# The last unit of the final stage run in two halves, and the offset rows of both attentions made for half of the queries

### What does this kernel compute?

```python
x = x + attention_0(layernorm(x))            # softmax(q k / 4) v, 16 heads of 16
x = x + experts(layernorm(x))                # top 2 of 8 experts, by Sinkhorn
# second attention: scores also get a bias table; its output is gated
gated = out @ w_gate + b_gate
a, g = jnp.split(gated, 2, axis=-1)
x = x + a * jax.nn.sigmoid(g)
# last part
x_q = jnp.clip(layernorm(x) / input_scale, -448, 448)
x_dq = x_q.astype(jnp.float8_e4m3fn).astype(x.dtype) * input_scale
x = x + jnp.einsum('bsi,oi->bso', x_dq, weight_fp8 * weight_scale) + bias
```

### What does the change do?

The offset rows are made by VectorE and ScalarE for the first 512 queries of slot 0 only. Four transfers instead of two, issued ahead of the other loads of that point, fill the second half of slot 0 and all of slot 1; the first scores of the second half wait for them. In the last stage, unit 7 is taken in two pieces of two tiles from the norming on, ScalarE moves unit 6 before it takes the step of unit 7, VectorE adds a unit before the exponents of the next in the last rounds, and each piece is stored by itself. Cut are hunks that only replace a unit by a piece.

```diff
@@ -1004,7 +1004,7 @@
     BY_POOL, THIRD_FROM, THIRD_TO = ((0, 1), (0, 3), (1, 5), (1, 7)), S - HALF + P, S + 3 * P
 
 
-    SHIFTED = (PAIR, PAIR, PAIR * DMA)
+    SHIFTED = (PAIR, PAIR, 2 * PAIR * DMA)
 
     PREPARING = ((0, 5), (0, 7), (1, 1), (1, 3))
 
@@ -1194,7 +1194,6 @@
         self.load(e, 0)
 
     def sync(self, e):
-        self.copy_rows(e)
         if self.tables is not None:
             self.load_third(e, 0)
         for w in self.work:
@@ -1317,8 +1316,8 @@
         s, pair = at % 2, int(w[0] == "score1")
         ps = self.buffer(w)
         self.wait_empty(e, w)
-        if half == 0 and kt == 0:
-            which = 2 if s else pair
+        if kt == 0 and at < 2:
+            which = 2 if at or half else pair
             e.wait_ge(self.m.shifted[which], self.SHIFTED[which] * (self.layer + 1))
         if half == 0 and kt == 0 and pair == 0:
             e.wait_ge(self.qk.loaded[s], DMA * self.qk.DMAS * (at // 2 + 1))
@@ -1392,8 +1391,8 @@
 
         for side in range(PAIR):
             at = side * HEAD_ROWS
-            row = self.qk.qa[at:at + 1, 0, pair, :].rearrange("p (n c) -> p n c", c=P).bitcast(FP32R)
-            yield row, repeat(self.m.ones[at:at + 1, :], BT), self.m.shift[at:at + 1, 0:1]
+            row = self.qk.qa[at:at + 1, 0, pair, 0:HALF].rearrange("p (n c) -> p n c", c=P).bitcast(FP32R)
+            yield row, repeat(self.m.ones[at:at + 1, :], HALF // P), self.m.shift[at:at + 1, 0:1]
 
     def copy_rows(self, e):
 
@@ -1402,7 +1401,10 @@
             e.wait_ge(self.m.shifted[which], self.SHIFTED[which] * (self.layer + 1))
         for side in range(PAIR):
             rows = self.qk.qa[side * HEAD_ROWS:side * HEAD_ROWS + 1, :, :, :]
-            e.dma_start(rows[:, 1, :, :], rows[:, 0, :, :]).then_inc(self.m.shifted[2], DMA)
+            made = rows[:, 0, :, 0:HALF]
+            e.dma_start(rows[:, 0, :, HALF:S], made).then_inc(self.m.shifted[2], DMA)
+            e.dma_start(rows[:, 1, :, :].rearrange("r i (h q) -> r (i h) q", h=2),
+                        repeat(made[:, 0, :], 2 * PAIR)).then_inc(self.m.shifted[2], DMA)
 
     def dve(self, e):
         steps = self.m.dve
@@ -2579,6 +2581,8 @@
     UNITS = NT // TILES
     W = TILES * P
     BEHIND = 3
+
+    PIECES = (*((u, 0, 4) for u in range(NT // 4 - 1)), (NT // 4 - 1, 0, 2), (NT // 4 - 1, 2, 4))
     LOW_ROW = 32
 
     LOADS = ((0, 1), (1, 4), (4, UNITS))
@@ -2605,13 +2609,14 @@
         n = self.UNITS
         order = []
         for u in range(n + self.BEHIND):
-            before = u - self.BEHIND
             for i, kind in enumerate(("xq", "out")):
                 if u < n:
                     order.append(("gate", u, i))
-                if before >= 0:
-                    order.append((kind, before))
+                order.extend((kind, piece) for piece in self.of_unit(u - self.BEHIND))
         return order
+
+    def of_unit(self, u):
+        return [i for i, piece in enumerate(self.PIECES) if piece[0] == u]
 
     def allocate_weights(self, sb):
 
@@ -2680,33 +2685,34 @@
         for i, (a, z) in enumerate(self.LOADS):
             e.dma_start(self.x[:, a:z, :, :],
                         self.x2_src[a:z, :, :, :].rearrange("u p t d -> p u t d")).then_inc(self.x_in[i], DMA)
-        for u in range(self.UNITS):
-            e.wait_ge(self.added, u + 1)
-            e.dma_start(self.out_dst[u, :, :, :], self.x[:, u, :, :]).then_inc(self.out_done, DMA)
-        e.wait_ge(self.out_done, DMA * self.UNITS)
+        for n, (u, a, z) in enumerate(self.PIECES):
+            e.wait_ge(self.added, n + 1)
+            e.dma_start(self.out_dst[u, :, a:z, :], self.x[:, u, a:z, :]).then_inc(self.out_done, DMA)
+        e.wait_ge(self.out_done, DMA * len(self.PIECES))
 
     def pe(self, e):
         self.wait_weights(e)
         self.wait_split(e)
         for job in self.pe_order():
-            kind, u = job[0], job[1]
+            kind, n = job[0], job[1]
             if kind == "gate":
                 self.gate_pe(e, job)
             elif kind == "xq":
-                e.wait_ge(self.rounded, u + 1)
-                self.turn(e, job, self.xn[:, u % self.BEHIND, :, :], self.xq_full)
+                e.wait_ge(self.rounded, n + 1)
+                self.turn(e, job)
             else:
-                e.wait_ge(self.xq_moved, u + 1)
+                e.wait_ge(self.xq_moved, n + 1)
                 self.product_pe(e, job)
 
-    def turn(self, e, job, src, full):
-        ps = self.m.wide(self.ring.slot(job))
+    def turn(self, e, job):
+        u, a, z = self.PIECES[job[1]]
+        ps, w = self.m.wide(self.ring.slot(job)), (z - a) * P
         self.ring.wait_empty(e, job)
         for c in range(DC):
-            for t in range(self.TILES):
-                tr = e.transpose(ps[:, c * self.W + t * P:c * self.W + (t + 1) * P], src[:, t, c * P:(c + 1) * P],
-                                 self.m.ident[:, :])
-        tr.then_inc(full, 1)
+            for t in range(a, z):
+                tr = e.transpose(ps[:, c * w + (t - a) * P:c * w + (t - a + 1) * P],
+                                 self.xn[:, u % self.BEHIND, t, c * P:(c + 1) * P], self.m.ident[:, :])
+        tr.then_inc(self.xq_full, 1)
 
     def gate_pe(self, e, job):
         _, u, i = job
@@ -2740,17 +2746,21 @@
     def act(self, e):
         n = self.UNITS
         for u in range(n + self.BEHIND):
-            before = u - self.BEHIND
+            rows, moved = self.of_unit(u - 1), self.of_unit(u - self.BEHIND)
             if u < n:
                 self.sigmoid_act(e, u, 0)
-            if before >= 0:
-                self.moved_act(e, before)
-            if 1 <= u <= n:
-                self.rows_act(e, u - 1)
+            if u != n + 1:
+                for i in moved:
+                    self.moved_act(e, i)
+            for i in rows:
+                self.rows_act(e, i)
+            if u == n:
+                for i in self.of_unit(n - 2):
+                    self.moved_act(e, i)
             if u < n:
                 self.sigmoid_act(e, u, 1)
-            if 1 <= u <= n:
-                self.step_act(e, u - 1)
+            for i in rows:
+                self.step_act(e, i)
 
     def pair(self, u, i, part):
 
@@ -2764,28 +2774,39 @@
             e.wait_ge(self.gated, n - 1)
         e.activation(self.sg[:, i, :, :], self.pair(u, i, 1), ACT.Sigmoid).then_inc(self.sigmoid, 1)
 
-    def rows_act(self, e, u):
+    def rows_act(self, e, n):
+        u, a, z = self.PIECES[n]
         s = u % 2
         e.wait_ge(self.rooted, u + 1)
         if u >= self.BEHIND:
             e.wait_ge(self.xq_full, u - self.BEHIND + 1)
-        for t in range(self.TILES):
+        for t in range(a, z):
             row = e.activation(self.xn[:, u % self.BEHIND, t, :], self.x[:, u, t, :], ACT.Identity,
                                bias=self.nb[:, s, t:t + 1], scale=self.rs[:, s, t:t + 1])
         row.then_inc(self.normed, 1)
 
-    def step_act(self, e, u):
-
-        step = self.step[:, u % 2, :, :]
-        e.wait_ge(self.exponents, u + 1)
+    def rows_of(self, n):
+        u, a, z = self.PIECES[n]
+        return self.xn[:, u % self.BEHIND, a:z, :]
+
+    def steps_of(self, n):
+        u, a, z = self.PIECES[n]
+        return self.step[:, u % 2, a:z, :]
+
+    def step_act(self, e, n):
+
+        step = self.steps_of(n)
+        e.wait_ge(self.exponents, n + 1)
         e.activation(step, step, ACT.Relu, bias=self.least[:, 0:1], scale=self.STEP).then_inc(self.stepped, 1)
 
-    def moved_act(self, e, u):
-        e.wait_ge(self.xq_full, u + 1)
+    def moved_act(self, e, n):
+        u, a, z = self.PIECES[n]
+        e.wait_ge(self.xq_full, n + 1)
         if u >= 2:
             e.wait_ge(self.out_full, u - 1)
-        e.activation(self.xqT[:, u % 2, :, :].rearrange("p c n -> p (c n)").bitcast(FP32R),
-                     self.m.wide(self.ring.slot(("xq", u))), ACT.Copy).then_inc(self.xq_moved, 1)
+        e.activation(self.xqT[:, u % 2, :, a * P:z * P].bitcast(FP32R),
+                     self.m.wide(self.ring.slot(("xq", n)))[:, 0:DC * (z - a) * P].rearrange("p (c n) -> p c n", c=DC),
+                     ACT.Copy).then_inc(self.xq_moved, 1)
 
     def dve(self, e):
         n = self.UNITS
@@ -2793,17 +2814,21 @@
         e.reciprocal(self.inv[:, :], self.sc[:, 0:1])
         e.memset(self.least[:, :], -self.STEP * self.LEAST)
         for u in range(n + self.BEHIND):
+            behind, out = self.of_unit(u - 1), self.of_unit(u - self.BEHIND)
             if u < n:
                 self.gate_dve(e, u, 0)
-            if 1 <= u <= n:
-                self.exponents_dve(e, u - 1)
+            if u >= n:
+                for i in out:
+                    self.add_dve(e, i)
+            for i in behind:
+                self.exponents_dve(e, i)
             if u < n:
                 self.gate_dve(e, u, 1)
                 self.measure_dve(e, u)
-            if u >= self.BEHIND:
-                self.add_dve(e, u - self.BEHIND)
```

(33 more changed lines are left out.)

### What does the profiler show before the change?

How to read it: one execution, slowest core, us unless ns; L and a number is a source line. 1 busy time by engine, 2 the same in 40 slices (tenths; PEclk the granted TensorE clock), 3 DMA queues, 4 the chain that set the end, 5 groups by cost and what they waited for, 6 DMA issues and landing times. The chain is left out here.

```text
span 2135.6 us, 37887 instructions
## 1 busy us (share of the span) xinstructions
PE 1952.1 (91%) x12223; PEld 1126.5 (53%) x12223; DVE 1184.6 (55%) x2125; ACT 1379.9 (65%) x1584; POOL 803.7 (38%) x704
## 2 busy tenths in 40 slices
PE   6989999999946699999999999959899999999897
PEld 4822333333332588888888888857622222222255
DVE  4611135345667623332333333337599999999976
ACT  4689999999923233233233233226699999999943
POOL 2000111111110242433343343211179888898922
PEclk9999999999965699999999999979899999999998
DMA  5754334444110620211211220239926345373112
GB/s 184 250 107 69 47 74 90 90 83 86 41 41 8 238 83 28 90 68 43 92 42 71 92 85 23 87 128 341 278 47 136 62 62 122 47 156 60 45 45 70
DMA packets 76965, 203.63 MB, mean 95 GB/s; under 512 B 13093, under 2 KB 28263, under 8 KB 74665
## 3 DMA queue, kind: packets, MB, share of 16 engines
q1 hardware_dynamic: 68696, 181.49, 32.3%
q0 software_dynamic: 6816, 18.62, 2.6%
q10 hardware_dynamic: 1248, 0.92, 0.2%
HBM read 338.84 MB, written 60.03 MB: 187 GB/s over the span
## 5 line engine op out<-in xcount | busy, mean ns | idle before, releaser
L1327 PE MATMUL psum<-A_qa,A_ka 50*128 50x512 f32 x2048 | 409.4, 468 | 23.5 <-DVE A_qa L1411 7.3
L1327 PEld LDWEIGHTS psum<-A_qa,A_ka 50*128 50x128 f32 x2048 | 176.9, 186 | 474.0 <-DVE A1f_probs L1421 244.0
L2511 PE MATMUL psum<-e_w_high,e_xT 128*128 x1136 | 386.4, 401 | 3.9 <-DVE e_xT L2461 3.8
L1545 POOL TENSOR_TENSOR A1f_probs<-A1f_probs,A1f_bias 128x512 f32<-128x512 f32 x256 | 327.4, 1291 | 83.8 <-ACT A1f_probs L1379 83.4
L1421 DVE SCALAR_TENSOR_TENSOR A1f_probs<-psum,A1f_bias 128x1024 f32<-128x1024 f32 x256 | 311.6, 1217 | 25.5 <-PE psum L1327 21.8
L2468 DVE TENSOR_TENSOR e_hT<-psum,e_hT 128x1024 fp32r<-128x1024 f32 x71 | 86.9, 1224 | 421.4 <-ACT e_hT L2432 421.4
L1379 ACT ACTIVATE A0f_probs<-psum 128x1024 f32<-128x1024 f32 x256 | 316.4, 1236 | 0.0
L1367 ACT ACTIVATE A0f_probs<-psum 128x1024 f32<-128x1024 f32 x256 | 314.1, 1227 | 2.6 <-PE psum L1327 2.6
L1346 PE MATMUL psum<-A1f_probs,v 128*32 128x512 f32 x2048 | 275.3, 609 | 17.5 <-POOL A1f_probs L1545 16.5
L1371 ACT ACTIVATE A1f_probs<-A1f_probs 128x1024 f32<-128x1024 f32 x256 | 273.8, 1070 | 6.2 <-DVE A1f_probs L1421 5.3
L1346 PE MATMUL psum<-A0f_probs,v 128*32 128x512 f32 x2048 | 274.0, 607 | 0.0
(11 more groups left out here) (292 smaller groups left out, 2623.9 us busy)
## 6 DMA issues: line engine op xcount, KB each, us to landing
e_w_raw<-in_experts SPq DMA_DIRECT2D x73, 3072.0 KB, 11.5
qk_parts<-L_part SPq DMA_DIRECT2D x64, 512.0 KB, 4.1
A_qa<-qk_parts SPq DMA_DIRECT2D x192, 128.0 KB, 4.4
A_ka<-qk_parts SPq DMA_DIRECT2D x192, 128.0 KB, 6.5
om<-results SPq DMA_DIRECT2D x16, 512.0 KB, 7.3
A1f_bias<-tables SPq DMA_DIRECT2D x16, 384.0 KB, 8.1
A1f_bias<-tables SPq DMA_DIRECT2D x16, 320.0 KB, 10.8
L_x<-in_x SPq DMA_DIRECT2D x8, 512.0 KB, 8.0
```

The costliest lines, as they stand in the source:

```text
L1327: mm = e.matmul(ps[:, side * HALF:(side + 1) * HALF], self.qk.ka[rows, s, pair, kt * P:(kt + 1) * P].bitcast(FP32R), self.qk.qa[rows, s, p ...
L1545: e.tensor_tensor(fourth, fourth, self.bias_of(*w[1:], slice(self.FOURTH, GH)).rearrange("p h q -> p (h q)"), ALU.mult).then_inc(self.mult ...
L2511: mm = e.matmul(out, left[part].bitcast(FP32R), moving.bitcast(FP32R), start=start and i == 0, stop=stop and i == 2)
```

### How fast was the old version?

| what | value |
|---|---|
| time, median of three runs | 2132.67 us (2129.7 to 2139.15) |
| the profiled execution: time, span | 2137.36 us, 2135.6 us |
| PE, ACT, DVE, POOL busy | 91%, 65%, 55%, 38% |
| ScalarE's offset rows (L1359), x4 | 1.146 us each |
| copies of them to slot 1 (L1405), x4 | 0.608 us each to issue |
| first scores of the attentions | 114.05 and 1536.79 us |
| the last addition (L2855) | 2130.34 us, for 1.23 us |
| store of a unit, issue to landing | 2.8 us |

### What was expected?

TensorE is busy 91% but bounds neither place: attention starts wait for VectorE's rows, the last 20 us are a chain over four engines. 1.3 + 4.5 = 5.8 us off 2132.7 gives 2127.0 us, range 2121 to 2133.5.

### Faster or slower?

Run time stayed within half a per cent, down by 0.19%.

| | before | after |
|---|---|---|
| median of 20 runs each | 2133.76 us (2129.7 to 2139.15) | 2129.61 us (2127.31 to 2134.37) |
| ratio of the times | | 0.9981, 95% interval 0.9974 to 0.9987 |
| span of the profiled execution | 2135.6 us | 2131.7 us |

The kernel is 4.1 us faster: 0.19%, clear of the noise and within 0.5%. The median of before is 2132.67 us in its first three runs and 2133.76 us in 20.

The account below looks back on a forecast made before the run.

Parts of the forecast that it names:

- The step that the product of unit 6 stood in front of unit 7's transposes: Last 20 us: unit 7's transposes wait for product 6; moving unit 6 before unit 7's step comes 2.5 us earlier.
- The gain over the whole chain: Kernel end: last addition ends at about 2127.3 instead of 2131.6, 4.3 us less; some 2 if the clock stays low.
- 0.2 us for a smaller last store: Very end of the kernel: the last store, being smaller, saves 0.2 us on top of the chain's 4.3 us.
- 1.3 us for both attentions: Start of both attentions: VectorE's two rows take 0.41 us each instead of 0.743, so scores start some 0.65 us earlier each.
- The rival, that the four transfers would come late: Both attentions: late transfers or delayed loads cost 3 to 4 us each; 2137 us with the end's clock low; no separate chance.

### Why was the prediction right, and where it missed?

The prediction was 2127.0 us, 5.8 us faster than before; measured were 2129.61 us, 4.1 us faster (ratio 0.9981, interval 0.9974 to 0.9987). The direction held, the time lies in the predicted range of 2121 to 2133.5 us, and the change is within 0.5%, as forecast. Of the 2.6 us between the two times 1.7 are a smaller gain; the rest is mainly that the prediction started from the median of three runs, 2132.67 us, and 20 runs have 2133.76.

- **The main cause is the end of the last stage.** With the change of the last stage alone the kernel had the ratio 0.9981 (0.9972 to 0.999), the same as with all of the change; with the offset rows alone it had 1.0002 (0.9993 to 1.0011). From the norming of the last unit to the end of the last addition the profiled executions took 16.91 us before and 12.54 after. Before, ScalarE moved unit 6 behind its rounding step for unit 7, although TensorE stood idle until that move; the product of unit 6 started 5.67 us after the start of the norming before, and 3.03 us after it with the change.
- **The step that the product of unit 6 stood in front of unit 7's transposes was right.** With only the order of the steps changed, the product started 2.64 us earlier after the norming, where the prediction had 2.5, and the kernel had the ratio 0.999 (0.9981 to 1.0). That interval reaches to no gain at all, so the size of this part rests on the trace and not on the total.
- **The gain over the whole chain was right, the closeness in part luck.** The prediction had 4.3 us for the whole chain, with the product still at half the clock and the clock back for the last product; the trace shows 4.4. With the end unchanged and the offset rows alone changed, the clock came back during the product of unit 6, and the same stretch took 15.48 us instead of 16.91; the two executions with the whole new end took 12.54 and 12.47, so a pair of executions can show anything from 2.9 to 4.4 us. Taken alone, the halves gave the ratio 0.9985 (0.9976 to 0.9995): 0.95 us by an earlier product 6 and 1.4 us behind it; the rest of that run's 3.3 us is clock. The 0.95 us are not to be had twice, so both parts together (12.5 us from norming to addition) give less than the sum of order alone (13.9) and halves alone (13.6).
- **"0.2 us for a smaller last store" did not show.** The last store lands 3.7, 3.7 and 3.1 us after its issue in the three traces where it is 256 KB, and 3.5, 3.8 and 3.6 us where it is 512 KB. From the end of the last addition to the end of the span it takes 4.4, 4.3 and 3.9 us against 4.0, 4.5 and 4.2, so 0.2 us is less than the spread. A smaller store does land earlier where it is not the last: the first half takes 2.1 us in each trace, a whole unit mostly 2.8. The Trainium skill (DMA: Bandwidth & Descriptors, Anatomy of one DMA) splits a transfer of GpSimd's path into a fixed 2.0 us and a part that scales with the bytes. By its fit 256 KB less would be 0.6 us less, called an estimate here; these stores go by another path, where the first half takes 0.7 us less than a unit and the last store nothing that can be seen. Why the last store of a kernel lands late, whole or half, stays open.
- **"1.3 us for both attentions" was mis-sized, twice.** Half of the row takes VectorE 0.476 us and not 0.41 (0.743 before), so the scores start 0.53 us earlier, not 0.65. And a head start while TensorE's clock is low is not kept in full: a pair of exponentials takes 3.0 us there and 1.8 later, and where the clock comes back equally long after the rows' start, 0.2 to 0.3 us are left per attention, some 0.5 us for both. That was read from six traces; the total with the rows alone, 0.4 us slower with an interval from 1.5 us faster to 2.3 slower, neither shows nor excludes it. Together with the 4.4 us of the end that makes 4.9 us, inside the interval of the measured gain, 2.8 to 5.5 us.
- **The rival, that the four transfers would come late, did not happen.** The whole change is ahead of the kernel before by the same 0.5 us through the first eight exponentials of each attention, and neither ScalarE's nor TensorE's idle time at the scores is ever ended by the transfers of these rows. What then moves the difference, by +0.6 us in the first attention and by -2.0 us in the second, is the moment at which the clock is back.

The profiled pair alone would have misled: 2.5 us less in the second attention looks like the rows' gain. Most of it is not: with the clock back 17.9 us after the rows' start before and 12.5 after, at 0.4 us for each microsecond of delay, 2.2 us of it are the clock. Another trace with whole rows, with the clock back after 12.2 us, had that gain without the change of the rows (25th exponential at 27.96 us after the rows' start, against 30.43 before and 27.90 after).

### What carries over to other kernels?

In the last rounds of a pipeline, read each engine's fixed order again: a step that was harmless in the steady state (a move behind a longer step) can be what the idle engine waits for, and swapping two steps let TensorE start its next product 2.6 us earlier. Splitting the last unit pays for what stands behind the last shared wait (here 1.4 us), not for what overlaps with it; on the last store it showed nothing. A head start in a stretch at TensorE's lower clock may be worth only its share at the full one (here 0.2 to 0.3 of 0.53 us); compare such stretches in several traces, at an equal moment of the clock's return, before crediting the change. A median over few issues hides the one that counts: the two half stores have 2.9 us in the median, the first with 2.1 and the last with 3.7.

### What did the runs show of the hardware?

The granted clock fell to 0.50 (1.2 GHz) at the start of both attentions and at the end, around stretches in which TensorE had little to do (4.62 us idle ahead of the product of unit 6 before the change, 1.98 us after it), and came back to 1.00 (2.4 GHz) at a moment that differs between executions: 9.0 to 11.2 us after ScalarE's rows start in the first attention, 12.2 to 17.9 us in the second. The same code then took up to 2.5 us more or less (25th exponential at 27.96 or 30.43 us with whole rows), and the end 15.48 or 16.91 us, so a part of the kernel's spread of 9 us can come from there. Another part comes from the start: the same code up to the first attention's rows took 109.1 to 112.9 us in the six traces. The Trainium skill (TensorE: Matmul & The Clock Gate, Part 1) says that the gate's phase varies from run to run, so that the same kernel meets it differently; these traces agree, with the numbers above. What decides the moment, and whether the rows' earlier start shifts it on average, stays open.
